# Local attention without the masked quarter of the scores: two heads stacked on the partitions

### What does this kernel compute?

```python
def local_attention(q, k, v):
    # bq, bk, bv: windows of 64; bk, bv: each window with the one before it
    sim = jnp.einsum('bhwid,bhwjd->bhwij', bq, bk)
    mask = (i < j) | (i > j + WINDOW) | (j == -1)
    sim = jnp.where(mask, -jnp.finfo(sim.dtype).max, sim)
    attn = jax.nn.softmax(sim, axis=-1)
    out = jnp.einsum('bhwij,bhwjd->bhwid', attn, bv)
```

### What was edited?

The scores of the masked quarter are not computed. The heads of one bank are taken in pairs: the last 64 queries of two heads lie one above the other on the partitions, in 128 columns ("late"), and so do their first 64 queries, in 64 columns ("early"), so that a bank holds 384 columns instead of 512. A head has two score matmuls with 64 query columns as weights, one of 128 and one of 64 moving columns, instead of one with 128 query columns. Maxima, subtraction and the copies of the transposed probabilities are two instructions each where they were one; the four exponentials of the second bank are over 128 or 64 columns instead of 128. The count of transposes and of weighing matmuls stays; the early ones are transposed into 64 partitions, and the weighing goes over 128 rows for both halves, with rows 64 to 127 of the early part kept at zero by one memset at the start (`probT` is now a tile of its own).

```diff
+    W = 64
+    BANKW = CH // 2 * 3 * W
-        bandm = sb("bandm", [128, 2, CH * 128], bf16)
+        bandm = sb("bandm", [128, BANKW], bf16)
-        prob = sb("prob", [128, 2, HL, 128])
+        prob = sb("prob", [128, 2, 2, BANKW])
-        probT = probX[:, 0, :, :]
+        probT = sb("probT", [128, HL, 128])
+        def late_cols(p):
+            return slice(p * 2 * W, (p + 1) * 2 * W)
+        def early_cols(p):
+            return slice((CH + p) * W, (CH + p + 1) * W)
...
                     for c in range(2):
                         r = slice(DL * c, DL * (c + 1))
-                        for half in range(2):
-                            eng.matmul(ps[64 * half:64 * (half + 1), LB_S + c, :], identb[r, r], bandm[r, half, :],
+                        for a in range(2):
+                            eng.matmul(ps[W * a:W * (a + 1), LB_S + c, 0:BANKW], identb[r, r], bandm[r, :],
                                        start=True, stop=True)
                     for h in range(HL):
                         r, c, i = DL * (h % 2), h % 2, h // 2
+                        p, a = i // 2, i % 2
                         q = qkT[r:r + DL, b, i * 128:(i + 1) * 128]
                         k = qkT[r:r + DL, b, INNER + i * 128:INNER + (i + 1) * 128]
-                        mm = eng.matmul(ps[:, LB_S + c, i * 128:(i + 1) * 128], q, k,
+                        eng.matmul(ps[W * a:W * (a + 1), LB_S + c, late_cols(p)], q[:, W:2 * W], k,
+                                   start=False, stop=True, skip_group_check=True)
+                        mm = eng.matmul(ps[W * a:W * (a + 1), LB_S + c, early_cols(p)], q[:, 0:W], k[:, 0:W],
                                         start=False, stop=True, skip_group_check=True)
...
-                    for h in range(c * CH, (c + 1) * CH):
-                        mm = eng.transpose(ps[:, LB_P[c], (h % CH) * 128:(h % CH + 1) * 128],
-                                           prob[:, s % 2, h, :], ident[:, :])
+                    for p in range(CH // 2):
+                        eng.transpose(ps[:, LB_P[c], p * 128:(p + 1) * 128], prob[:, s % 2, c, late_cols(p)], ident[:, :])
+                        mm = eng.transpose(ps[0:W, LB_P[c], 256 + p * 128:256 + (p + 1) * 128],
+                                           prob[:, s % 2, c, early_cols(p)], ident[:, :])
...
                     for i in range(CH):
-                        for w in (slice(0, 64), slice(64, 128)):
-                            mm = eng.matmul(ps[w, LB_P[c], i * (DL + 1):(i + 1) * (DL + 1)],
-                                            probT[:, c * CH + i, w], vl[:, s % VB, 2 * i + c, :], start=True, stop=True)
+                        w = slice(W * (i % 2), W * (i % 2 + 1))
+                        cols = slice(i * (DL + 1), (i + 1) * (DL + 1))
+                        eng.matmul(ps[0:W, LB_P[c], cols], probT[:, c * CH + 2 + i // 2, w],
+                                   vl[:, s % VB, 2 * i + c, :], start=True, stop=True)
+                        mm = eng.matmul(ps[W:2 * W, LB_P[c], cols], probT[:, c * CH + i // 2, w],
+                                        vl[:, s % VB, 2 * i + c, :], start=True, stop=True)
...
-                    eng.activation(probT[:, c * CH:(c + 1) * CH, :].rearrange("p a b -> p (a b)"),
-                                   ps[:, LB_P[c], :], ACT.Copy).then_inc(l_ptc.sem, 1)
+                    for rows_of, at in ((slice(0, 128), 0), (slice(0, W), 2)):
+                        eng.activation(probT[rows_of, c * CH + at:c * CH + at + 2, :].rearrange("p a b -> p (a b)"),
+                                       ps[rows_of, LB_P[c], at * 128:(at + 2) * 128], ACT.Copy).then_inc(l_ptc.sem, 1)
...
-                    for i in range(CH):
-                        h = CH + i
-                        eng.activation(prob[:, b, h, :], ps[:, LB_S + 1, i * 128:(i + 1) * 128], ACT.Exp,
-                                       bias=top[:, b, h:h + 1]).then_inc(l_exp1.sem, 1)
+                    for p in range(CH // 2):
+                        for cols, at in ((late_cols(p), 2 + p), (early_cols(p), 6 + p)):
+                            eng.activation(prob[:, b, 1, cols], ps[:, LB_S + 1, cols], ACT.Exp,
+                                           bias=top[:, b, at:at + 1]).then_inc(l_exp1.sem, 1)
...
-                    eng.tensor_reduce(top[:, b, 0:HL], ps[:, LB_S:LB_S + 2, :].rearrange("p c (h k) -> p (c h) k", k=128),
-                                      AX.X, ALU.max, negate=True).then_inc(l_max.sem, 1)
+                    for at, cols, n in ((0, slice(0, CH * W), 2 * W), (4, slice(CH * W, BANKW), W)):
+                        eng.tensor_reduce(top[:, b, at:at + 4].rearrange("p (c h) -> p c h", c=2),
+                                          ps[:, LB_S:LB_S + 2, cols].rearrange("p c (h k) -> p c h k", k=n),
+                                          AX.X, ALU.max, negate=True).then_inc(l_max.sem, 1)
...
-                    eng.tensor_tensor(prob[:, b, 0:CH, :], ps[:, LB_S, :].rearrange("p (h k) -> p h k", k=128),
-                                      bc(top[:, b, 0:CH].unsqueeze(2), [128, CH, 128]), ALU.add).then_inc(l_sub.sem, 1)
+                    for at, cols, n in ((0, slice(0, CH * W), 2 * W), (4, slice(CH * W, BANKW), W)):
+                        eng.tensor_tensor(prob[:, b, 0, cols].rearrange("p (h k) -> p h k", k=n),
+                                          ps[:, LB_S, cols].rearrange("p (h k) -> p h k", k=n),
+                                          bc(top[:, b, at:at + 2].unsqueeze(2), [128, CH // 2, n]), ALU.add).then_inc(l_sub.sem, 1)
...
+            eng.memset(probT[:, :, :], 0.0).then_inc(setup_z, 1)
```

More of the change, by code:

```diff
@@ L189, in build @@
         setup_n, setup_w, setup_o, setup_b = S("setup_n"), S("setup_w"), S("setup_o"), S("setup_b")
+        setup_z = S("setup_z")
         setup_q, setup_u = S("setup_q"), S("setup_u")
@@ L214, in build @@
         l_qkt, l_qktc = signal("l_qkt"), signal("l_qktc")
-        l_s, l_pt, l_ptc, l_pv = (signal(n, HL // CH) for n in ("l_s", "l_pt", "l_ptc", "l_pv"))
-        l_max, l_sub, l_rsum, l_o, l_exp0 = (signal(n) for n in ("l_max", "l_sub", "l_rsum", "l_o", "l_exp0"))
+        l_s, l_pt, l_pv = (signal(n, HL // CH) for n in ("l_s", "l_pt", "l_pv"))
+        l_ptc = signal("l_ptc", 4)
+        l_max, l_sub = signal("l_max", 2), signal("l_sub", 2)
+        l_rsum, l_o, l_exp0 = (signal(n) for n in ("l_rsum", "l_o", "l_exp0"))
         l_exp1 = signal("l_exp1", CH)
@@ L247, in build @@
         block = ctx.enter_context(nc.Block())
-        late = [(shiftm[:, :], ins["c_shift"]), (sq[:, 0:256], ins["c_band"]), (ropel[:, :, :], ins["c_ropel"])]
+        late = [(shiftm[:, :], ins["c_shift"]), (sq[:, 0:3 * W], ins["c_band"]), (ropel[:, :, :], ins["c_ropel"])]
         N_CONST, N_MID, N_LATE = 3, 2, len(late)
@@ L604, in weigh @@
                     g = layer * NS + s
-                    eng.wait_ge(l_ptc.sem, after(l_ptc, g, 2 - c))
+                    eng.wait_ge(l_ptc.sem, after(l_ptc, g, 2 * (2 - c)))
                     if c == 1:
@@ L815, in prepare @@
                     eng.wait_ge(late_in, 16 * N_LATE)
-                    for half in range(2):
-                        eng.activation(bandm[:, half, :].rearrange("p (a b) -> p a b", a=CH),
-                                       bc(sq[:, 128 * half:128 * (half + 1)].unsqueeze(1), [128, CH, 128]), ACT.Copy).then_inc(setup_b, 1)
+                    for cols, of, n in ((slice(0, CH * W), slice(W, 3 * W), 2 * W), (slice(CH * W, BANKW), slice(0, W), W)):
+                        eng.activation(bandm[:, cols].rearrange("p (a b) -> p a b", b=n),
+                                       bc(sq[:, of].unsqueeze(1), [128, CH // 2, n]), ACT.Copy).then_inc(setup_b, 1)
                 eng.wait_ge(w_high, layer + 1)
@@ L842, in prob_T @@
                     if layer == 0 and s == 0:
-                        eng.wait_ge(x_pv.sem, after(x_pv, NS - 1))
-                    eng.activation(probT[:, c * CH:(c + 1) * CH, :].rearrange("p a b -> p (a b)"),
-                                   ps[:, LB_P[c], :], ACT.Copy).then_inc(l_ptc.sem, 1)
+                        eng.wait_ge(setup_z, 1)
+                    for rows_of, at in ((slice(0, 128), 0), (slice(0, W), 2)):
+                        eng.activation(probT[rows_of, c * CH + at:c * CH + at + 2, :].rearrange("p a b -> p (a b)"),
+                                       ps[rows_of, LB_P[c], at * 128:(at + 2) * 128], ACT.Copy).then_inc(l_ptc.sem, 1)
                 def high_part():
@@ L899, in exps @@
                     eng.wait_ge(l_sub.sem, after(l_sub, g))
-                    p = prob[:, b, 0:CH, :].rearrange("p a b -> p (a b)")
+                    p = prob[:, b, 0, :]
                     eng.activation(p, p, ACT.Exp).then_inc(l_exp0.sem, 1)
@@ L1561, in constants @@
     band = np.where((i < j) | (i > j + 64), f(-1e30), f(0))
-    band = np.concatenate([np.tile(band[0:64], (2, 1)), np.tile(band[64:128], (2, 1))], axis=1)
```

(1 more changed line is left out.)

### What does the profiler show before the change?

One profiled execution on the slowest core, in us unless ns is written; L12 is line 12 of the kernel. 1 busy time (PEld: TensorE's weight loads), 2 busy tenths in 40 slices (PEclk: granted clock), 3 DMA queues, 4 the chain that ended last, 5 costly groups with the idle time before them and its releaser, 6 DMA issues.

```text
span 929.3 us, 29421 instructions
## 1 busy us (share of the span) xinstructions
PE 880.3 (95%) x10794; PEld 757.8 (82%) x10794; DVE 825.9 (89%) x1699; ACT 688.0 (74%) x1521; POOL 625.8 (67%) x632
## 2 busy tenths in 40 slices
PE   5999999999789999999998999798999999998998
PEld 3688788888678888888887999587888888887998
DVE  4699999996899999999997787799999999997785
ACT  2567666766578888888886666597888888887564
POOL 3576777663678777778774444776877777774563
PEclk9999999999899999999999999899999999999999
DMA  6300100000000000000000000100000000000011
GB/s 197 96 3 4 40 4 4 4 2 4 1 2 2 2 2 2 2 2 2 2 2 2 12 2 1 24 2 2 2 2 2 2 2 2 1 2 1 18 32 46
DMA packets 17869, 12.45 MB, mean 13 GB/s; under 512 B 5012, under 2 KB 16192, under 8 KB 17728
## 3 DMA queue, kind: packets, MB, share of 16 engines
q1 hardware_dynamic: 17728, 10.57, 4.0%
HBM read 8.47 MB, written 2.10 MB: 11 GB/s over the span
## 4 chain that ended last, share of the span: by engine, by line
PE 37%; POOL 25%; DVE 20%; issue 13%; ACT 2%; DVEq 1%; SPq 0%; DMA 0%; POOLq 0%; ACTq 0%
POOL rn L1495 24%; DVE ss L1193 7%; PE ps L474 6%; PE ps L718 4%; PE ps L375 4%; DVE prob L1235 4%; PE ps L419 4%; PE ps L702 2%; PE ps L704 2%; PE ps L703 2%; PE ps L365 2%; PE ps L370 2%; DVE y_all L1262 2%; DVE ssc L1201 1%; DVE rot L1217 1%
## 5 line engine op out<-in xcount | busy, mean ns | idle before, releaser
L1495 POOL TENSOR_TENSOR rn<-ssc,nhalf 128x16 f32<-128x16 f32 x64 | 241.9, 3780 | 29.1 <-DVE ssc L1201 28.8
L1486 POOL TENSOR_TENSOR t<-raw,tab 128x512 f32<-128x512 f32 x128 | 163.1, 1297 | 94.4 <-DVE rot L1217 88.9
L860 ACT ACTIVATE raw<-ps 128x1024 f32<-128x1024 f32 x64 | 65.5, 1023 | 35.5 <-PE ps L519 35.4
L1053 DVE TENSOR_REDUCE top<-ps 128x8 f32<-128x1024 f32 x64 | 78.0, 1220 | 14.3 <-PE ps L365 10.5
L517 PE MATMUL ps<-wr,hr 128*128 128x512 f32 x192 | 88.3, 460 | 0.0
L610 PEld LDWEIGHTS ps<-vl,probX 128*64 128x64 f32 x2048 | 64.9, 137 | 24.8 <-issue 20.9
L560 PE MATMUL ps<-ident,rot 128*128 128x128 f32 x512 | 68.1, 277 | 17.0 <-DVE prob L1235 7.6
L761 ACT ACTIVATE probX<-ps 128x1024 f32<-128x1024 f32 x64 | 65.9, 1029 | 24.6 <-PE ps L375 24.3
L560 PEld LDWEIGHTS ps<-ident,rot 128*128 128x128 f32 x512 | 59.4, 142 | 28.3 <-DVE rot L1217 16.9
L1217 DVE TENSOR_TENSOR rot<-t,rn 128x1024 f32<-128x1024 f32 x64 | 78.9, 1232 | 2.9 <-issue 2.9
L1209 DVE TENSOR_TENSOR t<-t 128x1024 f32<-128x1024 f32 x64 | 78.4, 1225 | 3.4 <-POOL t L1486 1.2
(11 more groups left out here) (153 smaller groups left out, 2551.2 us busy)
## 6 DMA issues: line engine op xcount, KB each, us to landing
out_dram<-x_all SPq DMA_DIRECT2D x8, 256.0 KB, 2.3
wqkv<-L_ffn_wqkv_dram SPq DMA_DIRECT2D x2, 768.0 KB, 7.1
w<-L_ffn_w_dram SPq DMA_DIRECT2D x2, 341.0 KB
x_all<-x_dram SPq DMA_DIRECT2D x1, 512.0 KB, 6.1
y_all<-ctx_dram SPq DMA_DIRECT2D x1, 512.0 KB, 7.5
wol<-L_ffn_wo_dram SPq DMA_DIRECT2D x2, 256.0 KB, 4.8
x_all<-x_dram SPq DMA_DIRECT2D x1, 256.0 KB, 3.4
y_all<-ctx_dram SPq DMA_DIRECT2D x1, 256.0 KB, 5.4
```

The lines of the kernel that those rows point to most:

```text
L1053: eng.tensor_reduce(top[:, s % 2, 8 * half:8 * half + 8], ps[:, 2 * half:2 * half + 2, :].rearrange("p a (n k) -> p (a n) k", k=128), AX.X ...
L1486: eng.tensor_tensor(w[:, :, :, dst], r[:, :, :, src], bc(tab[:, 1:4:2, dst].unsqueeze(2), [128, 2, HL, H2]), ALU.mult)\
L1495: eng.tensor_tensor(rn[:, b, :], ssc[:, b, :], nhalf[:, :], ALU.pow).then_inc(l_rn.sem, 1)
```

### What were the times without the change?

| | before |
|---|---|
| median of 3 runs | 931.27 us (931.01 to 931.35) |
| the profiled execution's own time | 931.19 us |
| its span | 929.3 us |
| mean granted clock of TensorE | 0.993 |
| PE, PEld, DVE, ACT, POOL busy, of the span | 95%, 82%, 89%, 74%, 67% |
| the same in the stretch 300 to 400 us (local attention of layer 0) | 100.00, 83.71, 98.32, 86.75, 77.99 us of 100 |
| a step of the local attention (L1495 starts at 396.48, 404.66, 412.83) | 8.18 us, 32 for each of 2 layers |

### What was predicted before the run?

TensorE was to bind the local attention: scores plus 1.4 us, mask giving back 0.1 and gaps at most 0.25, so 1.0 us a step over some 60 steps, plus 60 us: likeliest 990 us, range 935 to 1010.

### Faster or slower?

The kernel now needs 0.73% less time.

The changed kernel takes 924.21 us (median of 4 runs, 923.98 to 925.1) where the kernel before took 931.14 us in the same session: a ratio of 0.9927, 95% interval 0.991 to 0.9944. That is 6.9 us less.

What follows compares the result with a forecast made beforehand.

Steps and rivals of the forecast that it cites:

- scores 1.4 us longer a step, of which 1.0 us was to reach the end: Local attention's score matmuls on TensorE: 2.3 us for eight heads where 0.93 was; 1.0 us a step expected after offsets.
- Three engines close to full, and what grows sets the end: Local attention step of 8.18 us: TensorE, VectorE and GpSimd nearly full; growth binds, shrinking helps only if all three shrink.
- Four passes of a head behind each other in one quadrant; only the last can overlap the next head: Score matmuls on TensorE: about 2.5 times 0.116 = 0.29 us a head, 2.3 us for eight.
- 0.125 us for passes behind each other: TensorE passes over 128 columns, all in the same rows and columns of the array; 0.058 us when heads alternate rows.
- The shorter mask gives back 0.1, gaps at most 0.25: TensorE in the local attention: the mask saves 0.1 us and gaps at most 0.25, against plus 1.4 for scores.
- The subtraction's 0.07 us a step, and nothing from the maxima: VectorE: subtraction saves 0.13 of 0.68 us, less 0.07 for another instruction; maxima's saving hides behind the 3.81 us inverse norm.
- The other side: Array overlaps four quadrants freely, scores under 0.93 us, subtraction's 0.07 to 0.1 us a step gained: about 926 us; faster 0.21.

### Why was the prediction wrong, and what the change gained?

The time fell by 0.7% because both of two equally long loops became shorter. In the kernel before, a step of 8.18 us was filled twice over: by VectorE's instructions in their order together with GpSimd's inverse norm, and by TensorE's sum. The change shortens the first by 0.07 us (the subtraction over 384 columns in two instructions holds VectorE 0.53 us instead of 0.60) and the second by some 0.35 us (mask and scores 1.07 us instead of 1.43), and the step becomes 8.11 us, set by VectorE and GpSimd.

The runs show this. With the shorter subtraction alone (one head left out of it and of its exponential, so that it has the changed kernel's width) the kernel before took 928.9 us instead of 931.3, and its steps fell back from 8.11 to 8.18 us once TensorE had become late. With a smaller score group alone (two heads left out) it took 930.0 instead of 931.5 us at unchanged steps of 8.18. With both it took 924.6 us, at steps of 8.11. With 0.20 us more subtraction the changed kernel's step grew by 0.20 us, and it took 936.0 us instead of 924.2.

The shorter steady steps are 3.1 of the 7.1 us by which the span shrank. Another 2.8 us come from the fills of the pipeline at the start of the two layers, 1.1 of them from one instruction (told in the last section), and 1.2 from the rest.

The forecast was 990 us, range 935 to 1010, for TensorE: scores 1.4 us longer a step, of which 1.0 us was to reach the end. A pass is one of the two records that an fp32 matmul leaves, and a quadrant is 64 rows by 64 columns of TensorE's array. Point by point:

- Three engines close to full, and what grows sets the end: right. When the score matmuls of the changed kernel were only put in another order (all of one quadrant of the array behind each other), they took 1.93 us instead of 0.89, the step went to 8.86 us and the kernel to 969.4 us.
- "Four passes of a head behind each other in one quadrant; only the last can overlap the next head": this step failed. It took TensorE for an engine that never starts a matmul before an earlier one that has to wait. The two passes of 128 columns of each of the first four heads started ahead of the first head's passes of 64 columns, and all four quadrants ran at once. The 2.3 us forecast were 0.89 us. The records before could not have told: there two passes on one half of the array's rows alternated with two on the other half. At 0.125 us for passes behind each other, an engine that keeps the order and one that does not both come to about 0.06 us a pass, and 0.058 was measured.
- The shorter mask gives back 0.1 us, gaps at most 0.25: the mask gave 0.16 (from its start to the first score pass 0.18 us instead of 0.34). TensorE's slack is now some 0.3 us, but it was about none before. With the shorter subtraction alone TensorE took over after some steps.
- The subtraction's 0.07 us a step, and nothing from the maxima: right. No row was given for its two terms (0.13 us saved, 0.07 us for the second instruction); the runs show their balance, 0.60 us down to 0.53. The unit norm still waits for the inverse norm, 0.19 us after the maxima's end.
- The other side, given as 926 us for four quadrants that overlap freely, and "faster" with a chance of 0.21: this is what happened, at 924.2 us. The mechanism is the one named, but that the number came so near is partly luck. It counted 0.07 us in all 64 steps, 4.5 us; the steady steps gave 3.1. It missed the fills: mask and scores are on the path in the second step, which went from 10.43 to 10.04 us (10.06 with two heads' scores left out), and one instruction gave 1.1 us.

The Trainium skill, in the page "TensorE: Matmul & The Clock Gate", section "Part 3: Packing small matmuls — row/col tiling", calls matmuls "strict FIFO, no reordering". By that rule the scores would have taken about the forecast's 2.3 us, as its sum keeps that order; the trace does not agree, with 0.89 us and with the order of the starts. The Trainium skill's page "TensorEngine Tiling (Array Packing)", section "Key Properties", says that different tiles can execute their weight loads and matmuls in parallel; the four quadrants at once agree with that.

What stays open: what the fill of layer 1 (1.2 us), the stretch between the layers (0.4 us) and the end (0.7 us) gained from, and why a few single steps of both kernels are longer by 0.1 to 0.3 us. How many passes can wait in a quadrant without holding up the others, some three or four, is inferred from two orders; no run varied it.

### What carries over to other kernels?

When two engines fill a step of the same length, a cut on either seems worth little (here 2.5 and 1.4 us, and 6.8 together); test both cuts together before either is dropped. Small matmuls that fall into different quadrants of the array are best issued in turn, a few passes for each: the same 32 passes took 0.89 us with the quadrants taken in turn and 1.93 us quadrant by quadrant. And when a rate is read from a trace, ask whether the pattern that it was measured in would tell apart the models that the new pattern will separate.

### What did the runs show of the hardware?

The score passes, in 64 x 64 quadrants, started out of the order of the program: eight passes of 128 columns (402.09 us) ahead of the first of 64 (402.31), where the program has two of each in turn. TensorE also starts passes of different column halves of the array out of order in the weighing of the values. There the program issues two passes for the early queries (L626, first column half) and then two for the late ones (L628, second half); the timeline of PE in the changed kernel:

```profile
404.56 0.27 PE L626 MATMUL ps<-vl,probT 128*64 128x65 f32 x1
404.56 0.27 PE L628 MATMUL ps<-vl,probT 128*64 128x65 f32 x1
404.66 0.22 PE L626 MATMUL ps<-vl,probT 128*64 128x65 f32 x1
404.67 0.22 PE L628 MATMUL ps<-vl,probT 128*64 128x65 f32 x1
```

They start in pairs, 0.01 us apart or less, one of each line.

A pass with 64 x 128 weights took 0.055 us with 64 moving columns and 0.058 us with 128, so halving the moving columns of such a matmul gained nothing.

A short VectorE instruction between two SBUF tiles took as long as if it waited for a whole GpSimd instruction. In one step of the fill, the cross attention's last normalisation took 1.41 us in the kernel before and 0.34 us in the changed one; timelines, of the kernel before first (L1486 and L1510 are GpSimd's two rotary products of about 1.3 us, L1107 and L1126 the normalisation):

```profile
261.62 2.52 POOL L1486 TENSOR_TENSOR t<-raw,tab 128x512 f32<-128x512 f32 x2 [1.49 <-DVE rot L1217]
...
262.81 1.41 DVE L1107 TENSOR_SCALAR y_all<-x_all,mv,rstd 128x128 f32<-128x128 f32 x1
```

```profile
261.11 2.60 POOL L1510 TENSOR_TENSOR t<-raw,tab 128x512 f32<-128x512 f32 x2 [1.49 <-DVE rot L1236]
...
262.23 0.34 DVE L1126 TENSOR_SCALAR y_all<-x_all,mv,rstd 128x128 f32<-128x128 f32 x1
```

Before, it came to the head of VectorE just as the second product began (262.85) and ended 0.08 us after that product's end. In the changed kernel it came 0.1 us before that border (262.35) and took no longer than usual (median of its 32 times before: 0.34 us). It began 1.19 us after the first product before, and 1.12 us after it now: the subtraction's 0.07 us lie just ahead of it and put it on the other side. That one step took 9.32 us before and 8.18 us after, 1.1 us of the 7.1. It was 8.17 us with the shorter subtraction alone, where the instruction took 0.34 us too, and 9.32 us again with one more subtraction in the changed kernel (1.28 us). That so small a shift crosses the border is luck. The Trainium skill, in the page "SBUF — State Buffer", section "SBUF: two separate sides", describes a pair of ports that GpSimd and some VectorE instructions share as an exclusive lock held for the whole instruction; the long case agrees with it. The short one does not quite: by the trace it began while the first product still ran, and was not longer for it. No run isolated the ports.
